# One scratch tensor with constant rows, fewer loads of rows, and a new order around the value pieces and the weight checks

## The edit

The variances move into the same scratch tensors as the features, with a row of constants behind them (1 for K, 0 for Q), so that one head is 18 rows of each part and a load takes 18, 36 or 54 partitions; a pair of heads then takes 12 loads instead of 24. The constants are stored once at the start; the maxima overwrite two of the zero rows of Q. Four value pieces instead of two stand ahead of the first row product, the others whole behind four row products each, and two warming matmuls go ahead of each of the last 12 first rows. GpSimd's queue starts on the weights when the maxima of head 0 have landed. VectorE makes its ten checks without waiting for ScalarE's last look, which it waits for behind the first normalising.

```diff
--- before.py
+++ after.py
@@ -32,7 +32,7 @@
 BANK = 512
 H, D = 16, 16
 VD = D + 1
-HR = D + 1
+HR = D + 2
 HT = H // 2
 PARTS = 3
 MAX_PARTS = 2
@@ -50,13 +50,13 @@
 
 HEAVY = 3
 HEAVY_ROWS = HEAVY * HR
-LIGHT_ROWS = 3 * HR
+LIGHT_ROWS = PARTS * HR
 
 
 HEAVY_AT = (0, 64)
 LIGHT_AT = (64, 0)
-MAX_AT = (LIGHT_AT[0] + LIGHT_ROWS, LIGHT_AT[1] + LIGHT_ROWS)
-ROWS = (LIGHT_AT[0] + LIGHT_ROWS + MAX_PARTS, HEAVY_AT[1] + HEAVY_ROWS)
+MAX_AT = tuple(at + PARTS * (D + 1) for at in LIGHT_AT)
+ROWS = 64 + HEAVY_ROWS
 
 PAIRS = H // 2
 ALONE = (0,)
@@ -170,8 +170,9 @@
 NV = S // (2 * P)
 PIECES = [("F", f) for f in range(FIRST_F)] + [("V", 0)] + [("F", FIRST_F + c) for c in range(KC)] + [("V", v) for v in range(1, NV)]
 LAST_ITEM_AT = 16
-V_FIRST = 2
-ROWS_AHEAD = (3, 3, 3, 3, 3, 1, 2, 2, 2, 2, 2, 2)
+V_FIRST = 4
+ROWS_AHEAD = (4, 4, 4, 4)
+FILL = 2
 
 ITEMS = [("F", 0), ("F", 1), ("F", 2), ("var", "Q"), ("F", 3), ("F", 4), ("F", 5), ("var", 0),
          ("F", 6), ("F", 7), ("F", 8), ("F", 9), ("var", 1)]
@@ -308,10 +309,8 @@
 
 
 
-        k_rows = nc.dram_tensor("k_rows", (2, D, HT, PARTS, S), BF16, kind="Internal").ap()
-        q_rows = nc.dram_tensor("q_rows", (2, D, HT, PARTS, NQ), BF16, kind="Internal").ap()
-        k_vars = nc.dram_tensor("k_vars", (2, HT, PARTS, S), BF16, kind="Internal").ap()
-        q_vars = nc.dram_tensor("q_vars", (2, HT, PARTS, NQ), BF16, kind="Internal").ap()
+        k_rows = nc.dram_tensor("k_rows", (2, HR, HT, PARTS, S), BF16, kind="Internal").ap()
+        q_rows = nc.dram_tensor("q_rows", (2, HR, HT, PARTS, NQ), BF16, kind="Internal").ap()
 
 
         wq_landed, wk_landed, wv_landed, const_landed, late_landed = sem("wq_landed"), sem("wk_landed"), sem("wv_landed"), sem("const_landed"), sem("late_landed")
@@ -321,6 +320,7 @@
         f_in_psum, squared_f, var_step = sem("f_in_psum"), sem("squared_f"), sem("var_step")
         hi_made, rest_made, mid_made, lo_made = sem("hi_made"), sem("rest_made"), sem("mid_made"), sem("lo_made")
         v_in_psum, v_copied = sem("v_in_psum"), sem("v_copied")
+        fixed_stored = sem("fixed_stored")
         stored = [sem(f"stored{s}") for s in range(len(ITEMS))]
         first_landed = [sem(f"first_landed{i}") for i in range(SLOTS)]
         slot_landed = [sem(f"slot_landed{i}") for i in range(SLOTS)]
@@ -345,8 +345,9 @@
         layer_lo = [sem(f"layer{i}_lo") for i in range(2)]
         down_made, scaled, y_made, out_stored = sem("down_made"), sem("scaled"), sem("y_made"), sem("out_stored")
 
-        SIDE_LOADS = 2 * 6
-        HEAVY_LOADS = 4
+        SIDE_LOADS = 2 * 3
+        HEAVY_LOADS = 2
+        FIXED_STORES = 4
 
         def store_count(s):
             kind, which = ITEMS[s]
@@ -359,14 +360,10 @@
                 first_heavy = (q_heavy_landed if q else k_heavy_landed) if p == 0 and side == 0 else landed
                 heavy, light = HEAVY_AT[side], LIGHT_AT[side]
                 dst, rows, first, then = (Q[p % SLOTS][side], q_rows, 2, 1) if q else (K[p % SLOTS][side], k_rows, 0, 0)
-                own, var = rows[tile, :, h], (q_vars if q else k_vars)[tile, h]
-                var_at, light_var_at = heavy + HEAVY * D, light + 3 * D
-                eng.dma_start(dst[heavy:heavy + D, :], own[:, first]).then_inc(first_heavy, DMA)
-                eng.dma_start(dst[heavy + D:var_at, :], own[:, then:then + 2]).then_inc(first_heavy, DMA)
-                eng.dma_start(dst[var_at:var_at + 1, :], var[first:first + 1]).then_inc(first_heavy, DMA)
-                eng.dma_start(dst[var_at + 1:var_at + HEAVY, :], var[then:then + 2]).then_inc(first_heavy, DMA)
-                eng.dma_start(dst[light:light_var_at, :], own).then_inc(landed, DMA)
-                eng.dma_start(dst[light_var_at:light_var_at + 3, :], var).then_inc(landed, DMA)
+                own = rows[tile, :, h]
+                eng.dma_start(dst[heavy:heavy + HR, :], own[:, first]).then_inc(first_heavy, DMA)
+                eng.dma_start(dst[heavy + HR:heavy + HEAVY_ROWS, :], own[:, then:then + 2]).then_inc(first_heavy, DMA)
+                eng.dma_start(dst[light:light + LIGHT_ROWS, :], own).then_inc(landed, DMA)
 
         def wait_stored(eng, items):
             for s in items:
@@ -383,14 +380,14 @@
                 sp.wait_ge(lo_made, s + 1)
                 if kind == "F":
                     w, tile, c = FEATS[which]
-                    dst = k_rows[tile, :, :, :, c * BANK:(c + 1) * BANK] if w else q_rows[tile]
+                    dst = k_rows[tile, 0:D, :, :, c * BANK:(c + 1) * BANK] if w else q_rows[tile, 0:D]
                     sp.dma_start(dst.rearrange("d h r t -> (d h) r t"), src[:, :, :] if w else src[:, ::-1, :]).then_inc(stored[s], DMA)
                 elif which == "Q":
                     for tile in range(2):
-                        sp.dma_start(q_vars[tile], src[32 * tile:32 * tile + HT, ::-1, :]).then_inc(stored[s], DMA)
+                        sp.dma_start(q_rows[tile, D], src[32 * tile:32 * tile + HT, ::-1, :]).then_inc(stored[s], DMA)
                 else:
                     for c in range(KC):
-                        sp.dma_start(k_vars[which, :, :, c * BANK:(c + 1) * BANK], src[32 * c:32 * c + HT, :, :]).then_inc(stored[s], DMA)
+                        sp.dma_start(k_rows[which, D, :, :, c * BANK:(c + 1) * BANK], src[32 * c:32 * c + HT, :, :]).then_inc(stored[s], DMA)
 
             def store_max(n):
 
@@ -409,14 +406,23 @@
             for c in range(1, KC):
                 sp.dma_start(x_in[:, c, :, :], t["x"][c]).then_inc(x_landed[c], DMA)
             sp.dma_start(w_in[2][:, :, :], t["wqkv"][2]).then_inc(wv_landed, DMA)
+            sp.wait_ge(warm_set, 1)
+            for tile in range(2):
+                sp.dma_start(k_rows[tile, D + 1].rearrange("h r (x t) -> (h r) x t", t=E),
+                             warm[0:HT * PARTS, :].unsqueeze(1).to_broadcast([HT * PARTS, S // E, E])).then_inc(fixed_stored, DMA)
+            sp.wait_ge(ones_set, 1)
+            for tile in range(2):
+                sp.dma_start(q_rows[tile, D + 1].rearrange("h r t -> (h r) t"), Q[0][0][32:32 + HT * PARTS, :]).then_inc(fixed_stored, DMA)
             for s in range(FIRST_ITEMS):
                 store_item(s)
-            sp.wait_ge(ones_set, 5 * SLOTS)
+            sp.wait_ge(ones_set, 4 * SLOTS)
+            sp.wait_ge(fixed_stored, FIXED_STORES * DMA)
             wait_stored(sp, K_ITEMS[0])
             load_rows(sp, 0, False)
             for s in range(FIRST_ITEMS, LAST_ITEM):
                 store_item(s)
             load_rows(sp, 1, False)
+            sp.wait_ge(first_landed[0], (SIDE_LOADS - HEAVY_LOADS) * DMA)
             store_max(0)
             store_item(LAST_ITEM)
             store_max(1)
@@ -459,19 +465,19 @@
                                w_stage[i][:, :]).then_inc(w_landed[i], DMA)
 
             for i in range(SLOTS):
-
-                nc.gpsimd.memset(K[i][0][96:ROWS[0], :], 1.0).then_inc(ones_set, 1)
                 for side in range(2):
+                    nc.gpsimd.memset(Q[i][side][32:64, :], 0.0).then_inc(ones_set, 1)
                     nc.gpsimd.memset(K[i][side][32:64, :], 1.0).then_inc(ones_set, 1)
-                    nc.gpsimd.memset(Q[i][side][32:64, :], 0.0).then_inc(ones_set, 1)
-            pool.wait_ge(ones_set, 5 * SLOTS)
+            pool.wait_ge(ones_set, 4 * SLOTS)
             nc.gpsimd.memset(V[:, :, :, D:VD], 1.0).then_inc(eps_set, 1)
             pool.wait_ge(eps_set, 1)
             nc.gpsimd.memset(eps[:, :], EPS).then_inc(eps_set, 1)
+            pool.wait_ge(fixed_stored, FIXED_STORES * DMA)
             wait_stored(pool, Q_ITEMS)
             for p in range(SLOTS):
                 load_rows(pool, p, True)
 
+            pool.wait_ge(max_landed[0], MAX_PARTS * DMA)
             for m, (n, lo) in enumerate(chunks):
                 i, turn = m % W_STAGE, m // W_STAGE
                 if turn:
@@ -694,13 +700,9 @@
                 for what, n in order.get(i, ()):
                     what(n)
 
-            dve.wait_ge(looked_at, 2 * LOOKS)
-            nc.vector.reduce_max(low_max[:, 0:1], low_sum[:, :], AX_X).then_inc(checked, 1)
             for k in range(LOOKS, len(chunks)):
                 chunk_landed(dve, k)
                 nc.vector.reduce_max(low_max[:, 1 + k - LOOKS:2 + k - LOOKS], low_half(k), AX_X).then_inc(checked, 1)
-            dve.wait_ge(checked, 1 + len(chunks) - LOOKS)
-            nc.vector.reduce_max(worst_low[:, :], low_max[:, :], AX_X).then_inc(worst_made, 1)
 
             def normalise(n, h0, h1):
 
@@ -716,9 +718,13 @@
             normalise(0, 0, HT)
             dve.wait_ge(headsT_in_psum, 1)
             nc.vector.tensor_copy(headsT[:, 0, :].rearrange("p (j q) -> p j q", j=QT), heads_t[:, :, :]).then_inc(headsT_made, 1)
+            dve.wait_ge(looked_at, 2 * LOOKS)
+            nc.vector.reduce_max(low_max[:, 0:1], low_sum[:, :], AX_X).then_inc(checked, 1)
+            dve.wait_ge(checked, 1 + len(chunks) - LOOKS)
```

(15 more changed lines are left out.)

## The computation

```python
qc = q - q.mean(axis=-1, keepdims=True)
kc = k - k.mean(axis=-1, keepdims=True)
cov = jnp.einsum('bhsd,bhtd->bhst', qc, kc) / D
q_var = jnp.var(q, axis=-1, ddof=1)
k_var = jnp.var(k, axis=-1, ddof=1)
scores = cov + q_var[..., :, None] * k_var[..., None, :] / D
attn = jax.nn.softmax(scores, axis=-1)
out = jnp.einsum('bhst,bhtd->bhsd', attn, v)
x = layernorm(x + out @ Wo)
h = silu(tlin(x, w1, s1)) * tlin(x, w2, s2)
h = gelu(tlin(h, h1, s)); h = gelu(tlin(h, h2, s))
x = layernorm(x + tlin(h, w3, s3))
```

## Where the time went without the edit

| what | value |
|---|---|
| median of 3 runs | 378.62 us |
| profiled execution, its own time | 380.61 us |
| its span on the slowest core (core 7) | 378.7 us |
| spans of cores 0 to 7 | 371.6, 362.9, 373.0, 357.2, 371.7, 356.4, 372.9, 378.7 us |
| mean granted clock of cores 0 to 7 | 0.907, 0.951, 0.897, 0.945, 0.936, 0.960, 0.916, 0.909 |
| TensorE busy on core 7 | 339.4 us (90%) |
| VectorE, ScalarE busy on core 7 | 239.8 us (63%), 219.4 us (58%) |
| TensorE waiting for loads of q_vars into Q, core 7 | 2.0 us in 2 waits |
| one row maximum on VectorE | 684 ns |

### Its profile

One profiled execution on the slowest core, in us unless ns is written; L12 is line 12 of the kernel. 1 busy time (PEld: TensorE's weight loads), 2 busy tenths in 40 slices (PEclk: granted clock), 3 DMA queues, 4 the chain that ended last, 5 costly groups with the idle time before them and its releaser, 6 DMA issues.

```text
span 378.7 us, 5224 instructions; the slowest of 8 cores (356.4 to 378.7 us)
## 1 busy us (share of the span) xinstructions
PE 339.4 (90%) x1895; PEld 163.7 (43%) x1895; DVE 239.8 (63%) x430; ACT 219.4 (58%) x438; POOL 61.0 (16%) x101
## 2 busy tenths in 40 slices
PE   6996999999979899899999899940997999999994
PEld 3342444423213223232323233510455888888884
DVE  5875555398979989899999789049016651212135
ACT  1685011144768798798989689850666662333443
POOL 9959601211211211121120000000000000000000
PEclk9999555558999999999999899995899999999999
DMA  7455995467888487766859200000000000000001
GB/s 210 165 181 118 226 216 148 122 200 215 233 198 233 127 204 211 198 169 201 230 136 209 55 0 2 0 2 0 1 2 3 0 2 0 2 0 0 0 3 55
DMA packets 23236, 40.49 MB, mean 107 GB/s; under 512 B 8606, under 2 KB 14600, under 8 KB 23208
## 3 DMA queue, kind: packets, MB, share of 16 engines
q0 software_dynamic: 7488, 23.70, 22.3%
q1 hardware_dynamic: 15720, 16.42, 18.1%
HBM read 23.83 MB, written 4.70 MB: 75 GB/s over the span
## 4 chain that ended last, share of the span: by engine, by line
PE 60%; DVE 13%; DMA 9%; SPq 9%; ACT 5%; issue 2%; ACTq 0%
PE ps_row L1005 19%; PE ps_sum L891 10%; PE ps_row L839 8%; PE ps_col L821 6%; PE ps_col L868 6%; DVE part_max L664 4%; DMA Q<-max_part 3%; DVE low_max L701 3%; ACT probs L559 3%; PE ps_row L868 3%; PE ps_col L879 2%; DMA Q<-q_vars 2%; PE ps_row L908 2%; SPq L402 2%; SPq L366 2%
## 5 line engine op out<-in xcount | busy, mean ns | idle before, releaser
L664 DVE TENSOR_REDUCE part_max<-ps_row 128x1 f32<-128x512 f32 x256 | 160.5, 684 | 35.4 <-PE ps_row L839 33.7
L559 ACT ACTIVATE probs<-ps_col 128x512 f32<-128x512 f32 x202 | 106.6, 605 | 54.2 <-PE ps_col L868 34.8
L839 PE MATMUL ps_row<-K,Q 51*128 51x512 bf16 x256 | 93.5, 435 | 6.6 <-DMA K<-k_vars 3.0
L868 PE MATMUL ps_col<-Q,K 51*128 51x512 bf16 x324 | 78.4, 397 | 5.0 <-DMA Q<-max_part 4.3
L891 PE MATMUL ps_sum<-probs,V 128*17 128x512 f32 x512 | 69.4, 615 | 0.7 <-ACT probs L559 0.7
L1005 PE MATMUL ps_row<-hid,weights 128*128 128x512 f32 x256 | 58.8, 391 | 0.0
L868 PEld LDWEIGHTS ps_col<-Q,K 51*128 51x128 bf16 x324 | 26.7, 97 | 72.5 <-ACT probs L559 41.5
L1005 PEld LDWEIGHTS ps_row<-hid,weights 128*128 128x128 f32 x256 | 48.1, 188 | 10.5
L754 DVE TENSOR_TENSOR hid<-raw,hid 128x512 fp32r<-128x512 f32 x24 | 16.5, 689 | 47.4 <-ACT hid L618 47.3
L868 PE MATMUL ps_row<-Q,K 51*128 51x512 bf16 x108 | 43.3, 401 | 1.3 <-ACT probs L559 1.3
L839 PEld LDWEIGHTS ps_row<-K,Q 51*128 51x128 bf16 x256 | 22.7, 112 | 27.7 <-issue 12.5
(11 more groups left out here) (102 smaller groups left out, 298.4 us busy)
## 6 DMA issues: line engine op xcount, KB each, us to landing
weights<-w_stage POOLq DMA_DIRECT2D x22, 512.0 KB, 6.2
w_stage<-in_ffn_h POOLq DMA_DIRECT2D x16, 512.0 KB, 4.9
k_rows<-stage SPq DMA_DIRECT2D x8, 384.0 KB, 5.0
K<-k_rows SPq DMA_DIRECT2D x16, 192.0 KB
w_stage<-in_ffn_w POOLq DMA_DIRECT2D x6, 512.0 KB, 5.7
x_in<-in_x_keys SPq DMA_DIRECT2D x4, 512.0 KB, 7.9
K<-k_rows SPq DMA_DIRECT2D x16, 128.0 KB
K<-k_rows SPq DMA_DIRECT2D x16, 64.0 KB
```

What stands on the lines that cost most here:

```text
L559: nc.scalar.activation(probs[g % 2][:, e, :], col_bank[COL_BANK[4 * g + e]][:, :], ACT.Exp).then_inc(exp_done, 1)
L664: nc.vector.reduce_max(part_max[:, p, side, tile, c:c + 1], ps_row[:, n % RRING * BANK:(n % RRING + 1) * BANK], AX_X).then_inc(row_free, 1)
L839: nc.tensor.matmul(ps_row[:, n % RRING * BANK:(n % RRING + 1) * BANK], Q[p % SLOTS][side][rows, tile:NQ:QT], K[p % SLOTS][side][rows, c * ...
L868: nc.tensor.matmul(col_bank[COL_BANK[k]][:, :], K[p % SLOTS][side][rows, tt * P:(tt + 1) * P], Q[p % SLOTS][side][rows, :], start=(half == ...
```

## Timing with the edit

The edit saved 6.6% of the run time.

The changed kernel took 360.84 us (median of 4 runs, 356.07 to 367.26) against 378.66 us (378.52 to 379.4). The ratio of the compared runs is 0.934, with a 95% interval of 0.920 to 0.949; that is about 354 us (0.9342 x 378.66). The median lies above it because in some executions one die ran at a lower clock than the other; the ratio is that of the compared runs, those without such a slowdown: 356.07 and 351.37 us, the second a fifth execution that the median of four doesn't hold.

What follows compares the result with a forecast made beforehand. TensorE was taken to bound the stage from 36 to about 75 us. Clock still falling on one core: 378.6 less 14 less 2, about 362; held: 356.4 less 14 is 342, with unevenness 348; predicted 349 us, 341 to 363.

Steps and rivals of the forecast that it cites:

- the 13.9 us go on every core: End of attention: with the weight checks run in VectorE's idle time, TensorE's 13.9 us wait for normalised heads goes; 14 us.
- the slowest cores take the course of a core that kept its clock: Stage from 36 to about 75 us: if the clock holds everywhere, slowest cores gain 22.3 us; if not, some 3 us.
- the course of the fast cores, taken over whole: Whole span with the clock held: the fastest core's 356.4 us less 14 is 342.
- some unevenness: Spread between cores with the clock held: another fast core took 362.9, so about 348 us instead of 342.
- half as many loads shorten the reloads by a few us: Reloads: half as many small loads save a few microseconds; two stalls for Q, 2.0 us together, mostly vanish.
- the weights' later start doesn't undo the gain: Weights start some 15 us later, idle time leaves room; strongest opposing case, crowded reloads and falling clock, about 382 us.

## Review

### Why the prediction was right, and where it missed

**The main cause.** Two gains make the measured 0.934, about 354 us for 378.7. VectorE's ten weight checks used to wait for ScalarE's last look and stood ahead of the normalising, so that TensorE waited 13.9 us for the first heads on every core; now they run behind the last row maximum, and the wait is gone. This place alone, put into the kernel before, brought 375.4 to 363.8 us; with the old place put back in the changed kernel, the 13.9 us returned on all eight cores and the ratio to the kernel before was 0.981. The second gain is TensorE's clock on the slowest cores: with two more value pieces ahead of the first row product the clock stays at full speed from 36 to 52 us on all cores, where it had fallen to half on five of eight, on the slowest until 87 us. This order with the warming matmuls, alone, brought 375.3 to 367.6 us; taken out of the changed kernel, it left 364.0 and 368.6 us against 351.4 and 356.1. Put in one at a time the two bring 11.6 and 7.8 us, 19.4 together; taken out one at a time they cost 15.8 and 12.5 us in the mean of the compared runs, 28.3 together; the ratio of the whole change stands for 24.9. At a spread of several us between runs nothing shows that they depend on each other.

**That the 13.9 us go on every core: right, and a little more went.** From a mark at ScalarE's copy of the sums of the sixth pair of heads to the end, the eight cores needed 155.5 to 158.1 us before (mean 156.8) and 139.5 to 141.5 after (mean 140.8): some 16 us less. The prediction had put 14 for it. The other 2 us go with the clock: in all three kernels with the old place of the checks it came out of the 13.9 us wait at 0.50 and stayed there for some us on every one of 24 cores; with the new place no core had it at 0.50 through a whole window of 4 us behind the mark.

**That the slowest cores take the course of a core that kept its clock: right in the first stage.** Core 7 did 135 matmuls from 36 to 75 us, warming not counted, where it had done 78, and its first exp came at 59.9 us for 76.2. The fall goes with a wait of TensorE ahead of the first row product: on core 7 before, the clock was 1.00 through its wait of 3.0 us and fell to 0.50 as it ended, at 36.6 us. In five kernels with the four value pieces ahead no core of 40 waited more than 0.2 us there, and none had its clock below 1.00 before 52 us. With the old order, 15 of 24 cores fell to half: all ten that waited 2.1 us or more, and five of those that waited 1.6 to 1.9 us, while others held through 1.95 and 2.02. So the wait makes the fall likely, but its length alone doesn't decide. The old order alone doesn't make the clock fall either: nine cores ran it and held, seven at 1.00 and two at 0.81. No kernel fills the wait and keeps the old order behind it, so what the denser order behind the wait adds stays open. The Trainium skill, "TensorE: Matmul & The Clock Gate", section "What's actually happening", says that the array's clock passes a gate that is throttled by default and released by activity, and that its two states are half and full speed; the records here agree in the two states, at 0.50 and 1.00 on nearly all cores, but not in the release: core 7 before stayed at 0.50 for some 50 us with TensorE busy for 37.72 of the 39 us from 36 to 75 us. By the same section the monitor runs on its own time and doesn't start anew with the kernel, which fits that cores with like waits differ; no run here shows the monitor itself.

**The term that was mis-sized: the course of the fast cores, taken over whole.** The prediction took 356.4 us, the fastest core's span before, less 14, and added some unevenness: 342 to 348 with the clock held. The time by the ratio was about 354. The end of attention gave its 14 and more, so what the prediction had too small is the part ahead of the mark. Seven cores held their clock in the traces with the old order, three before and four with the checks' place alone; they reached the mark at 199.1 to 204.8 us, mean 201.3. With the new order alone the eight cores came there at 199.4 to 208.9, mean 204.4, and in the changed kernel at 203.7 to 212.8, mean 207.5. So on a core that had held its clock the change costs some us: on core 5 the mark came 3.5 us later (203.66 for 200.14 us), and it gained 11.3 and not 14. The later first exp is a part of it, 59.1 us for 57.7 on core 5. The wait for the maxima to land in Q is another: in the mean of eight cores 3.0 us before, 3.1 with the new order alone, 6.1 in the changed kernel. It is also most of the unevenness: on the slowest core TensorE waited 9.3 us for the maxima and 2.6 us for the inputs, against 3.8 and 0.9 us on the fastest, together 7.2 us more, where 9.1 us lie between the two. And the clock still has a stretch at 0.50 on every core, from about 62 to about 72 us; the cores that had kept their clock before had such a stretch as well. The median of all runs, 360.8 us, lies higher still.

**That half as many loads shorten the reloads by a few us: right for the queue, nothing for the time.** Issuing a pair's loads from SyncE went from 13.5 us (24 loads, from 152.7 to 166.2 us) to 8.3 us (12 loads, from 160.2 to 168.5), and of TensorE's waits for Q's rows, 2.0 us on the slowest core and 1.1 in the mean of eight, 0.2 was left in the mean. But its wait for the maxima grew by 3.1 us in the mean; their median from issue to landing went from 3.3 to 4.4 us on the slowest core. It is not the weights' later start: with it taken out of the changed kernel the mean wait was still 5.8 us. Two kernels that differ only in scratch, loads and the weights' start took 367.6 and 369.5 us.

**That the weights' later start doesn't undo the gain: right.** On the slowest cores the first load began at 53.7 us for 42.6, 11 us later and not some 15, the last chunk moved at 214.6 us for 202.4, and VectorE's checks began at 226.8 us without a wait for them. With the weights early again the changed kernel took 349.3 and 353.6 us against 351.4 and 356.1; whether the later start costs a little can't be told from these.

### What to carry to other kernels

When the cores of a chip do the same work and finish up to 22 us apart, compare the fast core with the slow one by windows: the stage where their instruction counts part, here 157 against 78 from 36 to 75 us, names the cost. But don't take the fast core's whole course for what the change will leave: here the change cost the fast cores some us as well. Put independent work into a wait of TensorE ahead of a stage that TensorE bounds, and don't count on warming matmuls where another engine bounds the stage. And order an engine's closing work by what each piece waits for: a check that waits for another engine's last look shouldn't stand ahead of work that TensorE needs. Here that wait cost some 16 us, 2 more than its own length.

### What the runs showed of the hardware

A wait of 1.6 to 3.0 us can cost far more than itself: core 7 before waited 3.0 us and then ran at 0.50 until 87 us, with its first exp 18 to 20 us behind that of the three cores that held. TensorE was busy for 37.72 of the 39 us from 36 to 75 us, and the clock stayed down all the same.

A long wait costs its own length and a stretch at half clock behind it. The 13.9 us wait for the first heads ended at 241.28 us on core 5 before, and the clock was 0.50 until about 246 us; one transposing matmul of the heads took 0.48 us there, 0.27 us in the changed kernel at full clock.

In the changed kernel with the old order, cores 6 and 7 showed a third value of the clock; core 7 in the windows:

```profile
28.00:36.00 8.00, 8.00 (x27) 3.72 (x26) 4.56 (x7) 5.93 (x11) 5.48 (x10) 0.81 0.53 126
36.00:56.00 20.00, 20.00 (x65) 9.67 (x63) 16.97 (x29) 3.65 (x7) 1.16 (x3) 0.81 0.68 192
```

Core 7 spanned 353.3 us and core 6 358.6, the six that fell to 0.50 from 357.2 to 366.6. Core 7 came to its first row product at 35.6 us without any wait for K's rows. The Trainium skill, "TensorE: Matmul & The Clock Gate", section "Seeing it yourself", tells of a current limit that holds the whole die at 13/16, which is 0.8125. The rows agree in the number, but not in the die: cores 4 and 5 of the same die were at 1.00 from 10 to 30 us and from 124 to 220 us, while cores 6 and 7 had 0.81 from 20 to 60 us and again from 88 to 168 us. Nothing here shows the cause.
